# A transformer layer on one core: attention rows loaded four tiles at a time in the last stage, query and key loads issued over the first steps of attention, one running addition fewer in the last unit's blocks

**Trace summary.** How to read it: one execution, slowest core, us unless ns; L and a number is a source line. 1 busy time by engine, 2 the same in 40 slices (tenths; PEclk the granted TensorE clock), 3 DMA queues, 4 the chain that set the end, 5 groups by cost and what they waited for, 6 DMA issues and landing times.

```text
span 2227.7 us, 35594 instructions
## 1 busy us (share of the span) xinstructions
PE 2136.5 (96%) x11748; PEld 1470.5 (66%) x11748; DVE 1471.3 (66%) x2788; ACT 1207.2 (54%) x2149; POOL 1234.1 (55%) x522
## 2 busy tenths in 40 slices
PE   7999999998899999999999999999989999999988
PEld 5778777776445454545545455554469999999876
DVE  4333333336676677777767776776369999999934
ACT  4222222221255465556646555666579999999821
POOL 3122111112277798998979899799854444444300
PEclk9999999998699999999999999999999999999999
DMA  7332232342400202011030111001057644444477
GB/s 228 119 104 90 99 100 97 102 128 57 100 20 21 58 21 53 20 39 39 21 72 21 40 23 37 11 6 49 8 174 196 138 76 82 78 75 80 81 206 242
DMA packets 117670, 178.79 MB, mean 80 GB/s; under 512 B 22928, under 2 KB 47504, under 8 KB 117168
## 3 DMA queue, kind: packets, MB, share of 16 engines
q1 hardware_dynamic: 94496, 130.61, 20.4%
q0 software_dynamic: 18448, 38.24, 9.5%
q10 hardware_dynamic: 4608, 8.39, 1.0%
HBM read 104.95 MB, written 71.70 MB: 79 GB/s over the span
## 4 chain that ended last, share of the span: by engine, by line
PE 56%; DVE 6%; POOL 6%; DMA 4%; issue 1%; SPq 1%; ACT 1%; ACTq 0%; DVEq 0%; POOLq 0%
PE p_sc L1373 11%; PE p_o L1397 10%; PE p_prep L1349 10%; PE p_yr L1700 6%; PE p_gr L1689 6%; PE p_ur L1689 6%; POOL prob_sum L1184 6%; PE p_prep L1423 2%; DMA at<-attention_scratch 2%; DVE chunk_max L1263 2%; PE p_prep L1414 1%; DVE masked_scores L1266 1%; DVE masked_scores L1273 1%; DMA y_scratch<-ye,slot_token_and_weight 1%; PE p_hTr L1679 1%
## 5 line engine op out<-in xcount | busy, mean ns | idle before, releaser
L1184 POOL TENSOR_TENSOR prob_sum<-prob_sum,probs 128x2048 f32<-128x2048 f32 (+1 forms) x175 | 795.4, 4545 | 171.6 <-ACT probs L1230 130.9
L1230 ACT ACTIVATE probs<-p_sc 128x512 f32<-128x512 f32 x960 | 521.9, 601 | 363.6 <-PE p_sc L1373 247.5
L1263 DVE TENSOR_REDUCE chunk_max<-p_prep 128x1 f32<-128x1024 f32 x256 | 303.0, 1215 | 86.2 <-PE p_prep L1349 85.8
L1266 DVE CUSTOM_DVE_ANT_0 masked_scores<-p_prep,masked_tail 128x640 f32<-128x640 f32 (+3 forms) x256 | 252.4, 1019 | 90.4 <-PE p_prep L1349 90.2
L1397 PE MATMUL p_o<-probs,v_all 128*32 128x512 f32 (+3 forms) x2304 | 268.2, 538 | 0.1
L1549 POOL DMA_INDIRECT y_scratch<-ye,slot_token_and_weight x71 | 133.3, 1877 | 239.5 <-ACT ye L1624 239.5
L1634 DVE TENSOR_TENSOR gu_lr<-weights,gu_hr 128x704 fp32r<-128x704 f32 x284 | 240.3, 887 | 7.0 <-ACT gu_hr L1579 5.0
L1373 PE MATMUL p_sc<-q_rest,k_early 98*128 98x512 f32 x524 | 211.9, 437 | 5.5 <-DMA q_rest<-max_T 5.5
L373 POOL TENSOR_TENSOR hT_l<-hf,hT_h 128x512 fp32r<-128x512 f32 x40 | 51.9, 1298 | 296.7 <-ACT hT_h L434 296.7
L1579 ACT ACTIVATE gu_hr<-weights 128x704 fp32r x284 | 208.8, 788 | 9.6 <-DMA weights<-in_L_ffn_w_up 3.9
L1349 PE MATMUL p_prep<-k_early,q_rest 96*128 96x512 f32 (+2 forms) x608 | 191.4, 402 | 18.9 <-DVE chunk_max L1263 11.7
(11 more groups left out here) (218 smaller groups left out, 4220.5 us busy)
## 6 DMA issues: line engine op xcount, KB each, us to landing
q_rest<-q_columns_scratch SPq DMA_DIRECT2D x84, 256.0 KB, 4.6
q_columns_scratch<-qT_h SPq DMA_DIRECT2D x32, 256.0 KB, 2.0
q_columns_scratch<-qT_l SPq DMA_DIRECT2D x32, 256.0 KB, 2.1
xr<-in_L_attn_x SPq DMA_DIRECT2D x32, 256.0 KB, 2.9
xn_scratch<-xn SPq DMA_DIRECT2D x8, 1024.0 KB, 5.5
y_scratch<-y_sb SPq DMA_DIRECT2D x32, 256.0 KB, 2.0
attention_scratch<-o_sb SPq DMA_DIRECT2D x32, 256.0 KB, 5.0
at<-attention_scratch SPq DMA_DIRECT2D x32, 256.0 KB, 4.2
```

The lines of the kernel that those rows point to most:

```text
L1184: pool.tensor_tensor(total, total, probs_of(g)[:, t0:HG], ALU.add).then_inc(added, 1)
L1230: act.activation(probs_of(g)[:, qt], p_sc[:, n % SC_BANKS], ACT.Exp, scale=SCALE).then_inc(exp_done, 1)
L1263: dve.tensor_reduce(chunk_max[:, b % 2, at:at + 1], bank, AX.X, ALU.max).then_inc(x_read, 1)
L1266: dve.tensor_tensor_reduce(out=masked_scores[:, n % 2, 0:cols], in0=bank[:, 0:cols], in1=mask[:, 2 * QB - cols:2 * QB], scale=1.0, scalar= ...
```

**Old kernel.**

| what | before |
|---|---|
| median of 3 executions | 2233.96 us (2230.29 to 2237.64) |
| the profiled execution, its own time | 2229.41 us |
| its span | 2227.7 us |
| mean granted TensorE clock | 0.975 |
| PE busy | 2136.5 us (96%) |
| PE weight load / DVE / ACT / POOL busy | 66% / 66% / 54% / 55% |

**Computes.**

```python
xn = _layernorm(x)
# attention
Q = (xn @ Wq + bq).reshape(B, T, 16, 32); K, V = ...   # 2 key/value heads of 32
scores = einsum('bqkgd,bskd->bkgqs', Qg, K) / sqrt(32), masked above the diagonal
attn = softmax(scores, axis=-1)
attention = einsum('bkgqs,bskd->bqkgd', attn, V).reshape(B, T, 512) @ Wo + bo
# experts
scores = softmax(xn @ gate_w); topk_w, topk_idx = top_k(scores, 2)
g = silu(xn @ w_gate[e]) * (xn @ w_up[e])
routed = sum over the chosen e of topk_w * (g @ w_down[e])
shared = silu(xn @ sw_gate) * (xn @ sw_up) @ sw_down
out = x + attention + routed + shared
```

**Modification.** Three things change.

In the combination the attention rows of tiles 0 to 3 are still loaded one tile each, into `at_near`; from tile 4 on, one transfer brings four tiles (1 MB, in runs of 2 KB where a tile's were 512 bytes) into `at_far` and `at_near` in turn. The load of tiles 4 to 7 is issued once the experts' weights are no longer read, ahead of the wait for the last scatter; the load of tiles t+4 to t+7 at every fourth tile, after the low part of tile t-1 is made.

At the start of attention, the loads of the queries of blocks 3 to 7 and of the second pair's keys, which SyncE issued together after `set_max(0)`, are issued one block at each of the first five steps, the keys at the sixth, with the `set_max` of the steps in between.

In the last unit, GpSimd adds one step fewer in every block: before only in the unit's first block (16 steps); now also in its blocks of 12, 8 and 4 steps, where TensorE sums those steps.

```diff
             def by_gpsimd(g):
 
                 _, qb, kt = place(g)
-                return 0 < kt <= ADDED_UP_TO[qb] - (block_of(g) == LAST_UNIT)
+                return 0 < kt <= ADDED_UP_TO[qb] - (block_of(g) >= LAST_UNIT)
...
                 set_max(0)
-                for b in range(3, 2 * NQB):
-                    load_q(b)
-                load_k(1)
                 for g in range(NG):
+                    if g < 2 * NQB - 3:
+                        load_q(3 + g)
+                    elif g == 2 * NQB - 3:
+                        load_k(1)
                     for a in BESIDE[g]:
                         if a[0] == "fin":
                             set_max(a[1])
...
+            at_far = sb("at_far", [P, GROUPS, QB])
...
-            at = sb("at", [P, IN_RING, GROUPS, P])
+            at_near = sb("at_near", [P, GROUPS, QB])
...
+            def rows_of(t):
+
+                return (at_near, at_far)[t // 4 % 2][:, :, t % 4 * P:(t % 4 + 1) * P]
+
             def upper(act, t):
-                act.wait_ge(at_loaded[t % IN_RING], 16 * (t // IN_RING + 1))
+                if t < 4:
+                    act.wait_ge(at_first[t], 16)
+                else:
+                    act.wait_ge(at_loaded[t // 4 % 2], 16 * ((t // 4 + 1) // 2))
                 wait(act, a_done, t - IN_RING + 1)
                 if t == 0:
                     act.wait_ge(dn_lo, HC * SLOT_TILES)
-                act.activation(at_h[:, t % IN_RING], at[:, t % IN_RING], ACT.Copy).then_inc(at_hi, 1)
-
-            def load_at(sp, t):
-                sp.dma_start(at[:, t % IN_RING], at_d[t // KT * GROUPS:(t // KT + 1) * GROUPS, :,
-                                                      t % KT * P:(t % KT + 1) * P].rearrange("g p q -> p g q")
-                             ).then_inc(at_loaded[t % IN_RING], 16)
+                act.activation(at_h[:, t % IN_RING], rows_of(t), ACT.Copy).then_inc(at_hi, 1)
+
+            def load_tile(sp, t):
+                sp.dma_start(rows_of(t), at_d[0:GROUPS, :, t * P:(t + 1) * P].rearrange("g p q -> p g q")
+                             ).then_inc(at_first[t], 16)
+
+            def load_four(sp, n):
+                sp.dma_start((at_near, at_far)[n % 2][:], at_d[n // NQB * GROUPS:(n // NQB + 1) * GROUPS, :,
+                                                               n % NQB * QB:(n % NQB + 1) * QB].rearrange(
+                    "g p q -> p g q")).then_inc(at_loaded[n % 2], 16)
 
             def combine_sync(sp):
                 for s in o_stored:
                     sp.wait_ge(s, 16 * len(BLOCKS) // 2)
                 sp.wait_ge(gu_used, DK * SLOT_TILES)
-                for t in range(IN_RING):
-                    load_at(sp, t)
+                for t in range(4):
+                    load_tile(sp, t)
                 sp.wait_ge(dn_lo, HC * SLOT_TILES)
+                load_four(sp, 1)
                 sp.wait_ge(y_stored, 16 * SLOT_TILES)
                 for t in range(TILES):
                     k = t % IN_RING
-                    if t >= IN_RING:
-                        sp.wait_ge(at_lo, t - IN_RING + 1)
-                        load_at(sp, t)
+                    if t % 4 == 0 and 4 <= t < TILES - 4:
+                        sp.wait_ge(at_lo, t)
+                        load_four(sp, t // 4 + 1)
                     wait(sp, out_done, t - IN_RING + 1)
                     sp.dma_start(y_in[:, k], y_t[t]).then_inc(y_loaded[k], 16)
```

More of the change, by code:

```diff
@@ L1711, in layer_kernel @@
             acc = sb("acc", [P, IN_RING, D])
+            at_far = sb("at_far", [P, GROUPS, QB])
             sb("pad_to_rows", [P, (W_GU + HC * D) * E + 2 * W_GU + H + 2 * HC * D + 2 * D + 2 * HC * P + HC * P
-                               + GROUPS * D - 2 * GROUPS * D - 2 * GROUPS * IN_RING * P - 2 * IN_RING * D])
-            at = sb("at", [P, IN_RING, GROUPS, P])
+                               + GROUPS * D - 2 * GROUPS * D - 2 * GROUPS * IN_RING * P - 2 * IN_RING * D
+                               - GROUPS * QB])
+            at_near = sb("at_near", [P, GROUPS, QB])
             banks = [pb(f"p_a{n}", [P, D]) for n in range(8)]
@@ L1718, in layer_kernel @@
             wo_loaded, wo_hi, wo_lo = sem("wo_loaded"), sem("wo_hi"), sem("wo_lo")
-            at_loaded = [sem(f"at_loaded{k}") for k in range(IN_RING)]
+            at_first = [sem(f"at_first{t}") for t in range(4)]
+            at_loaded = [sem("at_loaded0"), sem("at_loaded1")]
             y_loaded = [sem(f"y_loaded{k}") for k in range(IN_RING)]
@@ L1775, in lower @@
                     dve.wait_ge(at_hi, t + 1)
-                    dve.tensor_tensor(at_l[:, t % IN_RING], at[:, t % IN_RING], at_h[:, t % IN_RING], ALU.subtract
+                    dve.tensor_tensor(at_l[:, t % IN_RING], rows_of(t), at_h[:, t % IN_RING], ALU.subtract
                                       ).then_inc(at_lo, 1)
```

**Estimate beforehand.** The prediction took the combination's load loop as the largest term, with TensorE setting the pace once opened. It summed 11 + 5 + 3 = 19 us of 2234 to 2215 us, 8 times in 10 between 2205 and 2226.

**Outcome.** Change in run time: -1.2%.

| what | before | after |
|---|---|---|
| median | 2234.53 us (2230.29 to 2237.64) | 2207.47 us (2204.69 to 2211.04) |
| ratio after / before, 95% interval | | 0.9881 (0.9856 to 0.9906) |
| the profiled execution, its own time | 2229.41 us | 2204.69 us |
| its span | 2227.7 us | 2202.9 us |
| mean granted TensorE clock | 0.975 | 0.982 |

What follows compares the result with a forecast made beforehand.

Steps and rivals of the forecast that it cites:

- The combination was bound by a loop through four engines, and the change opens it: Combination: ScalarE waits 71.9 us for `at` tiles issued behind VectorE's finished tile; fetching four tiles ahead lets TensorE set the pace.
- The combination's gain, 11 us: Combination: 104.1 us from first matmul to last addition becomes 92.0 us of TensorE plus 1 us for `y_in`, 11 us sooner.
- Bursts of 1 MB in front of `y_in` and the stores, the strongest way to a slower kernel: Combination: six 1 MB transfers each hold up `y_in` and stores about 4 us; 24 us replace the 11 gained, giving 2250 us.
- The wait for GpSimd in the last unit, 5 us: Last unit, 12-step block: 3.57 us wait ends, 3.3 us clock loss mostly behind it, about 0.6 us given back; counted 5 us.
- The start of attention, 3 us and up to 5 more: Block 1's 3.31 us wait for maxima behind bulk loads: 2 us, plus 1 us for clock; up to 5 more if clock holds.

**Why the time came out so: the prediction point by point.**

The main cause of the 27 us is the combination. With its edits alone the kernel took 2215.40 us beside 2234.24 us (ratio 0.9918, 0.9895 to 0.9940), about 19 of the 27 us, and in the trace of the changed kernel the stage, from its first matmul to the end of the span, takes 91.4 us where it took 107.4 us. The prediction added up 19 us, 8 too few: 11 for the combination, 5 for the last unit and 3 for the start of attention. Each part alone took 18.8, 3.9 and 3.6 us less in the medians (the last of these is not clear of noise), so nearly all that was missing is in the combination.

**The combination was bound by a loop through four engines, and the change opens it: right.** The prediction read from ScalarE's 71.9 us of waiting that each tile's rows were requested only behind VectorE's finished tile, and said that with loads issued ahead TensorE would set the pace. After the change ScalarE waits 5.3 us for rows, and TensorE runs all 384 matmuls in one piece of 88.02 us. In a trace with the old combination the chain shows the loop: load 3.8 us, ScalarE's copy 0.64 us, 0.6 us of VectorE's subtraction for the low part, VectorE's addition 0.70 us, SyncE's issue 0.32 us, and again, 6.2 us and more for two tiles for which TensorE needs 5.5 us. With the same order of loads but single tiles in runs of 512 bytes the kernel took 2208.47 us, no more than the scatter away from the changed kernel's 2207.47 us: the gain comes from how far ahead a load is issued, not from its size.

**The combination's gain, 11 us: too small.** This term of the sum was mis-sized, by 5 us in the traces. The prediction put TensorE's own pace at 92.0 us for the stage, from a piece of the chain in which 24 matmuls take 5.75 us, and added 1 us for the first wait on `y_in`. Such a piece is 0.25 us longer than 24 matmuls of the unbroken run (5.50 us). It holds all of its last matmul (0.39 us, where the next would start 0.23 us after it), which is 0.16 us of that, and a slow first step behind a gap (0.33 us from start to start), which is 0.10 us; an unbroken run has them once, not sixteen times. The stage's 384 matmuls took 88.0 us, and there was no wait for `y_in` on TensorE. 11 + 4 + 1 = 16 us, which is what the traces differ by (107.4 - 91.4).

**What the 16 us are made of: not split in the prediction.** With the load of tiles 4 to 7 put back behind the last scatter, and everything else as changed, the stage takes 99.0 us and the kernel 2214.31 us: one stop of 5.25 us and a stretch at the lower clock behind it, about 7 us, that the one early load saves. The rest of the distance to the unchanged stage, 107.4 - 99.0 = 8.4 us, is the loop. This split is a bound: the load put back was one of 1 MB, while the unchanged stage waited there for a single tile. TensorE's timeline of the kernel before shows that stop, at tile 4, and the next one:

```profile
2134.56 0.79 PE L1769 MATMUL p_a<-wo_h,at_h 128*128 128x512 f32 x1 [3.19 <-DVE at_l L1776]
...
2161.03 0.50 PE L1769 MATMUL p_a<-wo_h,at_h 128*128 128x512 f32 x1 [1.45 <-DVE at_l L1776]
```

The lower clock behind the stop (0.82 and 0.75 in the two slices of 8 us from 2128.3) cost up to 0.18 x 8 + 0.25 x 8 = 3.4 us more, so that stop and clock make up to 6.6 us of the 16, and the loop, with nine shorter stops of 7.1 us in all, the rest, 9.4 us or more. The loop's cost is not a fixed number: in two more traces with the old combination the stage took 111.1 and 110.7 us, so the execution that the prediction read was a cheap one, which may be why the medians gain more (18.8 us with this part alone) than its trace offered.

**Bursts of 1 MB in front of `y_in` and the stores, the strongest way to a slower kernel: did not come, though its cause is there.** VectorE does wait 8.6 us for `y_in`, and the longest landing of a `y_in` rose from 4.7 to 8.1 us. TensorE never waits for it: `y_in` is requested up to four tiles ahead, and `p_a` has six banks. The DMA engines moved 307 GB/s over the middle of the stage where they had moved 243 GB/s.

**The wait for GpSimd in the last unit, 5 us: right about the wait, only in part about the clock.** The prediction's figures for it, 3.57 us of waiting and 3.3 us of lost clock less 0.6 us of extra matmuls, add up to 6.3 us, of which it counted 5. The 3.57 us wait is gone. In the changed kernel's trace the granted clock of that stretch (1590 to 1620 us) is 1.00 instead of 0.89, and attention ends 3.9 us sooner relative to its last unit's start. But in two of the four traces with the new additions the clock of the same stretch is 0.89 again, as it falls at another place. From its first block's output to the first matmul of the experts the last unit takes 56.4 us in two of these traces and 58.6 us in the other two, and 59.7, 60.3 and 62.3 us in the three with the old additions, so the wait went with the change, but not in every execution the lower clock that the prediction tied to it. With the change of the last unit's additions alone the kernel took 2230.36 us beside 2234.24 us, ratio 0.9982 (0.9969 to 0.9995). The prediction left out the experts behind it: in the changed kernel they take 3.3 us longer, though the stage also scatters from run to run (484.5 to 486.3 us with the old additions, 486.6 to 491.5 us with the new), and the medians with the change of the additions alone show nothing given back. In the changed kernel the chain goes there through the landing of gathered and scattered rows while the experts' weights are loaded, and in the kernel before mostly through TensorE; that this is what costs the time is not shown:

```profile
1623.02 8.60 DMA xg<-xn_scratch,slot_token_and_weight
...
1656.46 6.12 DMA y_scratch<-ye,slot_token_and_weight
...
1663.69 6.88 DMA y_scratch<-ye,slot_token_and_weight
```

**The start of attention, 3 us and up to 5 more: the cause is right, the size is not settled.** The prediction held that the bulk loads ahead of the small transfers of maxima made block 1 wait. The maxima of block 1 had waited behind the bulk: with the old order three traces show waits of 3.31, 2.34 and 6.26 us, and their last issues ended at 584.3, 585.1 and 582.3, so that the earlier the issue the longer the wait; TensorE went on between 587.9 and 589.5 whatever the issue. With the new order four traces show 0.92 or 0.93 us. The lower clock behind the wait is shortened, not gone: between 588 and 600 us the granted clock is 0.50 in each trace with the old order, and 0.57 to 0.75 with the new. The Trainium skill, "DMA: Bandwidth & Descriptors", section Queues, rings and completion order, says that each engine consumes the descriptors of one ring in order; the traces fit this, since in the kernel before the DMA share stays at 1.06 until 584 us and is 0.66 over the next 4 us, and block 1, whose maxima were issued behind that bulk of 4.7 MB, starts at 587.9. What this is worth at the end is open. At the start of the last unit the four traces with the new order stand 4.2 to 10.2 us ahead of the kernel before, the two others with the old order 0.4 us behind and 3.4 us ahead, yet with the new order of the loads at the start alone the kernel took 2230.64 us beside 2234.24 us, ratio 0.9989 (0.9975 to 1.0004), which is no gain that the measurement resolves; the 5 us more that the prediction allowed, 8 us in all, would be a ratio of 0.9964, outside the interval.

The three parts measured alone multiply to 0.9918 x 0.9989 x 0.9982 = 0.9889, within the interval of the whole (0.9856 to 0.9906), so there is no sign that they work on each other.

**What to carry to other kernels.**

When a ring of buffers is short of its pace, follow the chain over one full round and count how many tiles the round carries: a load that stands in program order behind a wait for a finished tile closes a loop through every engine, and issuing it a few tiles earlier opens that loop, whatever the transfer's size. Take an engine's own pace from start-to-start times of its instructions, not from the length of a short piece of the chain, which holds the whole of its last instruction and a slow first step that a long run does not repeat. When one wait is removed, look whether the lower clock that followed it now follows the next stop instead. Time saved in one stage must be followed to the end of the kernel, and in several executions: one trace gave back all of the last unit's gain, the median of twelve executions did not.

**What the runs showed of the hardware.**

- TensorE waited 2.3 to 6.3 us for the eight stores of maxima, 2 KB each, when 4.7 MB of loads had been issued on the same queue ahead of them, and 0.9 us when 1.6 MB had been issued ahead of them and had landed.
- Transfers with runs of 512 bytes carried 298 GB/s at a DMA share of 0.94, transfers in which the attention rows came in runs of 2 KB 307 GB/s at 0.90; a stage that seemed near the DMA engines' limit at a share of 0.80 and 243 GB/s was not. In the fullest slices of 8 us it was 367 to 370 GB/s at a share of 1.08 to 1.11 against 404 GB/s at 1.05.
- A stop of TensorE of 5.25 us cost about 2 us more through the lower clock behind it (0.66 over the next 5 us).
- The scatter with addition landed in 4.9 to 5.1 us in the median late in the experts' stage, from 1900 us on in four traces (at most 5.5 us between 2000 and 2095 us). Between 1640 and 1700 us, while the experts' weights were being loaded, its median was hardly longer, 5.2 and 5.3 us in two traces, but single ones took 6.1 to 8.3 us.
